# A two-layer transformer: stacks loaded in halves, small TensorE work moved to other positions, and the maxima's transposes in another PSUM bank

**Profile.** One profiled execution on the slowest core, in us unless ns is written; L12 is line 12 of the kernel. 1 busy time (PEld: TensorE's weight loads), 2 busy tenths in 40 slices (PEclk: granted clock), 3 DMA queues, 4 the chain that ended last, 5 costly groups with the idle time before them and its releaser, 6 DMA issues. The chain is left out here.

```text
span 1180.2 us, 37303 instructions
## 1 busy us (share of the span) xinstructions
PE 1130.0 (96%) x13132; PEld 809.1 (69%) x13132; DVE 952.5 (81%) x2399; ACT 815.2 (69%) x1793; POOL 588.1 (50%) x1131
## 2 busy tenths in 40 slices
PE   3999999999999999999999998999999999999995
PEld 2466677677777777777666676777777777777664
DVE  4878888888888888888886777889889998888753
ACT  2278767777777777767766666777777777777672
POOL 4433233232333323233232666777777777777662
PEclk9999999999999999999999999999999999999998
DMA  5865443434434343443424234445454555454400
GB/s 148 215 154 143 101 109 87 114 84 104 101 86 117 89 103 94 94 108 83 115 69 115 71 97 94 111 116 122 119 122 117 128 128 124 112 126 118 98 17 18
DMA packets 113707, 126.06 MB, mean 107 GB/s; under 512 B 15697, under 2 KB 103922, under 8 KB 104306
## 3 DMA queue, kind: packets, MB, share of 16 engines
q1 hardware_dynamic: 113090, 123.41, 43.2%
q10 hardware_dynamic: 432, 0.27, 0.1%
HBM read 84.32 MB, written 37.75 MB: 103 GB/s over the span
## 5 line engine op out<-in xcount | busy, mean ns | idle before, releaser
L593 ACT ACTIVATE probs<-b 128x512 f32<-128x512 f32 x896 | 530.0, 597 | 279.3 <-PE b L1097 275.1
L783 DVE TENSOR_REDUCE negmax<-a 128x2 f32<-128x512 f32 (+1 forms) x896 | 600.8, 682 | 126.4 <-PE a L1074 118.3
L1074 PE MATMUL a<-kstack,qstack 72*128 72x256 bf16 (+1 forms) x2048 | 353.5, 265 | 12.9 <-DMA kstack<-parts_scratch 9.3
L1097 PE MATMUL b<-qstack,kstack 75*128 75x256 bf16 (+1 forms) x2048 | 344.4, 259 | 2.2 <-ACT probs L593 1.8
L1074 PEld LDWEIGHTS a<-kstack,qstack 72*128 72x128 bf16 x2048 | 174.2, 99 | 123.2 <-DVE negmax L783 49.2
L1120 PE MATMUL o<-probs,vpad 128*32 128x256 f32 (+1 forms) x4096 | 246.7, 358 | 2.1 <-POOL probs L461 2.1
L461 POOL TENSOR_SCALAR_AFFINE_SELECT probs<-probs 128x256 f32<-128x256 f32 (+1 forms) x384 | 184.4, 489 | 80.9 <-ACT probs L593 77.8
L1097 PEld LDWEIGHTS b<-qstack,kstack 75*128 75x128 bf16 x2048 | 182.2, 97 | 27.4 <-ACT probs L593 5.3
L472 POOL TENSOR_TENSOR resid<-qk,parts 128x512 f32<-128x512 f32 x64 | 76.1, 1189 | 187.8 <-ACT parts L642 187.7
L1120 PEld LDWEIGHTS o<-probs,vpad 128*32 128x32 f32 x4096 | 109.3, 109 | 81.0 <-issue 16.2
L1071 PE MATMUL a<-mask,ident_bf 128*128 128x256 bf16 (+1 forms) x384 | 119.4, 311 | 2.2 <-DMA kstack<-parts_scratch 2.2
(11 more groups left out here) (137 smaller groups left out, 1684.5 us busy)
## 6 DMA issues: line engine op xcount, KB each, us to landing
qstack<-parts_scratch SPq DMA_DIRECT2D x192, 192.0 KB
kstack<-parts_scratch SPq DMA_DIRECT2D x192, 192.0 KB
parts_scratch<-parts SPq DMA_DIRECT2D x64, 384.0 KB, 2.6
parts_scratch<-parts SPq DMA_DIRECT2D x64, 128.0 KB, 2.5
out_dram<-x_sb SPq DMA_DIRECT2D x32, 128.0 KB, 7.0
x_sb<-in_x_dram SPq DMA_DIRECT2D x7, 512.0 KB, 4.2
qstack<-maxT SPq DMA_DIRECT2D x64, 24.0 KB
w_late<-in_w_late_dram SPq DMA_DIRECT2D x2, 672.5 KB, 5.7
```

The costliest lines, as they stand in the source:

```text
L593: nc.scalar.activation(probs[:, layer.probs_at(it.n, c), :], bank_b[c % 2][:, :], ACT.Exp)\
L783: nc.vector.tensor_reduce(out=negmax[:, it.n % 2, qt, heads[0]:heads[-1] + 1], in_=bank_a[c % 2][:, :].rearrange("p (h k) -> p h k", k=key ...
L1074: mm = nc.tensor.matmul(ps[:, i * keys:(i + 1) * keys], qstack[0:KROWS, it.n, h * T + qt * P:h * T + qt * P + P], kstack[0:KROWS, it.n, h ...
L1097: mm = nc.tensor.matmul(bank_b[c % 2][:, i * nq:(i + 1) * nq], kstack[0:KROWS + MROWS, it.n, h * T + kt * P:h * T + kt * P + P], qstack[0: ...
```

**Timings so far.**

| | before |
|---|---|
| time, median of 3 runs | 1186.52 us (1184.45 to 1187.06) |
| profiled execution | 1181.86 us, span 1180.2 us |
| PE (TensorE) busy | 1130.0 us, 96% |
| DVE (VectorE) busy | 952.5 us, 81% |
| ACT (ScalarE) busy | 815.2 us, 69% |
| POOL (GpSimd) busy | 588.1 us, 50% |

**Task.**

```python
x = L0_attn_x                                      # (32, 256, 128) float32
x = x + _L0_attn_ref(_layernorm(x), ...)           # 16 heads of 8, full softmax attention
x = x + _L0_ffn_ref(_layernorm(x), ...)            # 8 experts of 32; argmin of losses picks an adapter
x = x + _L1_attn_ref(_layernorm(x), ...)           # 16 heads of 8, rotary, causal
x = x + _L1_ffn_ref(_layernorm(x), ...)            # sigmoid(xr @ W_r.T) * (relu(xk @ W_k.T)**2 @ W_v.T)

# attention, of either layer
scores = jnp.einsum('bhqd,bhkd->bhqk', q, k) / sqrt(8)     # (causal: masked above the diagonal)
out = jnp.einsum('bhqk,bhkd->bhqd', softmax(scores), v)
```

**Change tried.** Five things change. The stacks are loaded in two halves (heads 0 to 7, then 8 to 15), each with its own semaphore, with 12 DMAs of half the size instead of 6; scores A wait for the half that they read. In the first half the maxima's transposes go from position 5 to position 2, ahead of the Gram products, and from bank m0 to m1. Also there, the first P*V block goes from position 6 to 5 and the down projection from 15 to 14. In the second half the maxima's transposes go from position 7 to 5, behind the first P*V block, and from m1 to m0, the bank of the values; they wait until the values have been moved out of it. Also there, the projection of the values goes from 4 to 3, ScalarE's move of them from 5 to 4, its move of the maxima from 8 to 6, and the transposes back from 10 to 9. The waits on banks follow.

```diff
--- before.py
+++ after.py
@@ -14,6 +14,7 @@
 NPART = 3
 KROWS = NPART * NPART * HD
 MROWS = NPART
+HALF = H * T // 2
 PIECE = 4
 EPS = 1e-5
 
@@ -100,7 +101,9 @@
         self.qk_ready = sem("qk_ready") if causal else self.qk_moved
         self.part_rounded, self.part_taken, self.parts_ready = (
             sem("part_rounded"), sem("part_taken"), sem("parts_ready"))
-        self.parts_stored, self.stacks_loaded = sem("parts_stored"), sem("stacks_loaded")
+        self.parts_stored = sem("parts_stored")
+
+        self.stacks_loaded = [sem("lower_stacks_loaded"), sem("upper_stacks_loaded")]
         self.v_in_psum, self.v_ready = sem("v_in_psum"), sem("v_ready")
         self.a_scored, self.a_maxed = sem("a_scored"), sem("a_maxed")
         self.msplit_step, self.mparts_ready = sem("msplit_step"), sem("mparts_ready")
@@ -136,6 +139,8 @@
                         self.b_chunks += [(region, ab, kt, range(2), 0), (region, ab, kt, range(2, 4), 0)]
                 self.block_last.append(len(self.b_chunks) - 1)
         self.NA, self.NBC, self.NK = len(self.a_chunks), len(self.b_chunks), len(self.block_last)
+
+        self.weighed_at = {5: 0, 8: 1, 11: 2} if causal else {5: 0, 10: 1, 14: 2}
         self.block_of = [next(k for k in range(self.NK) if self.block_last[k] >= c) for c in range(self.NBC)]
         self.sig = Signals(lambda nm: sem(f"a{index}_{nm}"), causal)
 
@@ -152,20 +157,20 @@
 
 
 AT = (
-    dict(F_GRAM=2, TX=1, LAST_PV=2, F_TX=3, QK=4, TMAX=5, F_LOSS=5, TOUT=7, F_UP=8, TBACK=10,
-         F_H=11, Y=12, V=13, F_DOWN=15, PV_AFTER=3, M_KR=None, M_TX=None, M_V=None,
+    dict(TX=1, TMAX=2, F_GRAM=2, LAST_PV=2, F_TX=3, QK=4, F_LOSS=5, TOUT=7, F_UP=8, TBACK=10,
+         F_H=11, Y=12, V=13, F_DOWN=14, M_KR=None, M_TX=None, M_V=None,
          STATS=2, F_MOMENTS=3, CENTRE=4, COSINES=6, ROPE_SUM=7, F_EXPERT=6, DIVIDE=8, F_UPDATE=9,
          F_STATS=10, F_BIAS=12, UPDATE=13, F_CENTRE=14,
          M_MIXED=None, M_GATE=None, M_CENTRE=None, M_STATS=None,
-         F_HID=0, MOVE_X=2, OUT=3, F_MOVE_X=4, MOVE_Q=5, MOVE_K=6, SWAP=5, MOVE_MAX=6, ROUND1=7, ROUND2=9, MOVE_BACK=10,
+         F_HID=0, MOVE_X=2, MOVE_MAX=2, OUT=3, F_MOVE_X=4, MOVE_Q=5, MOVE_K=6, SWAP=5, ROUND1=7, ROUND2=9, MOVE_BACK=10,
          F_RELU=13, MOVE_V=14, M_ACT=None, M_SQUARE=None, M_MOVE_X=None,
          SPLIT=0, RSTD=3, BIAS=12, SINES=6, REST1=8, REST2=10, F_RSTD=12, M_RSTD=None, M_DELTA=None),
-    dict(TX=0, F_DOWN=1, F_GRAM=1, F_TX=2, M_V=2, LAST_PV=2, QK=3, F_LOSS=3, V=4, TOUT=6, TMAX=7, F_UP=8, M_TX=8,
-         TBACK=10, M_KR=9, F_H=10, Y=11, PV_AFTER=3,
+    dict(TX=0, F_DOWN=1, F_GRAM=1, F_TX=2, M_V=2, LAST_PV=2, QK=3, F_LOSS=3, V=3, TOUT=6, TMAX=5, F_UP=8, M_TX=8,
+         TBACK=9, M_KR=9, F_H=10, Y=11,
          M_STATS=0, STATS=1, F_STATS=1, M_CENTRE=4, F_MOMENTS=2, M_GATE=3, M_MIXED=6, F_EXPERT=4, COSINES=5,
          F_CENTRE=6, DIVIDE=7, ROPE_SUM=8, F_UPDATE=9, CENTRE=9, F_BIAS=11, UPDATE=11,
-         M_SQUARE=0, MOVE_X=1, F_HID=2, OUT=3, F_MOVE_X=3, SWAP=4, MOVE_Q=4, MOVE_K=4, MOVE_V=5, MOVE_MAX=8,
-         M_MOVE_X=9, ROUND1=9, MOVE_BACK=10, M_ACT=10, ROUND2=11, F_RELU=11,
+         M_SQUARE=0, MOVE_X=1, F_HID=2, OUT=3, F_MOVE_X=3, SWAP=4, MOVE_Q=4, MOVE_K=4, MOVE_V=4, MOVE_MAX=6,
+         M_MOVE_X=9, ROUND1=9, MOVE_BACK=9, M_ACT=10, ROUND2=11, F_RELU=11,
          REST2=0, M_DELTA=1, F_RSTD=4, SPLIT=3, SINES=5, RSTD=6, M_RSTD=2, REST1=10, BIAS=11),
 
     dict(dict.fromkeys(("TX", "F_DOWN", "F_GRAM", "F_TX", "LAST_PV", "QK", "F_LOSS", "V", "TOUT", "TMAX", "F_UP",
@@ -174,7 +179,7 @@
                         "F_MOVE_X", "SWAP", "MOVE_Q", "MOVE_K", "MOVE_V", "MOVE_MAX", "ROUND1", "MOVE_BACK", "ROUND2",
                         "F_RELU", "REST2", "F_RSTD", "SPLIT", "SINES", "RSTD", "REST1", "BIAS")),
          M_STATS=0, M_MIXED=1, M_CENTRE=3, M_GATE=4, M_DELTA=0, M_RSTD=1, M_SQUARE=0, M_ACT=2, M_MOVE_X=4,
-         M_KR=1, M_V=2, M_TX=3, PV_AFTER=3),
+         M_KR=1, M_V=2, M_TX=3),
 )
 
 
@@ -323,16 +328,16 @@
             return bank_a[0] if S.table() == 2 else mt
 
         def max_bank(S):
-            return (m0 if S.kind() == 0 else m1)[0:NPART * H, 0:T // 2].bitcast(BF16)
+            return (m1 if S.kind() == 0 else m0)[0:NPART * H, 0:T // 2].bitcast(BF16)
 
         block = ctx.enter_context(nc.Block())
 
         @block.sync
         def _(sp):
-            def stack_rows(n, first):
+            def stack_rows(n, first, half):
 
                 ap = scratch[n, first, :, :]
-                return bass.AP(ap.tensor, ap.offset, [[H * T, NPART * HD], [1, H * T]])
+                return bass.AP(ap.tensor, ap.offset + half * HALF, [[H * T, NPART * HD], [1, HALF]])
 
             def load_stacks(it):
                 sig = it.layer.sig
@@ -350,13 +355,17 @@
 
                 last = it.before(1)
                 if last:
-                    sp.wait_ge(last.layer.sig.stacks_loaded, last.count(16 * NLOADS))
-                    sp.sem_inc(apart, 1)
-                for third in range(NPART):
-                    rows = slice(third * NPART * HD, (third + 1) * NPART * HD)
-                    sp.dma_start(qstack[rows, it.n, :], stack_rows(it.n, 0)).then_inc(sig.stacks_loaded, 16)
-                    sp.dma_start(kstack[rows, it.n, :], stack_rows(it.n, NPART + third))\
-                        .then_inc(sig.stacks_loaded, 16)
+                    for loaded in last.layer.sig.stacks_loaded:
+                        sp.wait_ge(loaded, last.count(16 * NLOADS))
+                        sp.sem_inc(apart, 1)
+                for half in range(2):
+                    heads = slice(half * HALF, (half + 1) * HALF)
+                    for third in range(NPART):
+                        rows = slice(third * NPART * HD, (third + 1) * NPART * HD)
+                        sp.dma_start(qstack[rows, it.n, heads], stack_rows(it.n, 0, half))\
+                            .then_inc(sig.stacks_loaded[half], 16)
+                        sp.dma_start(kstack[rows, it.n, heads], stack_rows(it.n, NPART + third, half))\
+                            .then_inc(sig.stacks_loaded[half], 16)
 
             def carry_max(it):
                 sig = it.layer.sig
@@ -391,8 +400,9 @@
 
                 old = it.before(4)
                 if old:
-                    sp.wait_ge(old.layer.sig.stacks_loaded, old.count(16 * NLOADS))
-                    sp.sem_inc(apart, 1)
+                    for loaded in old.layer.sig.stacks_loaded:
+                        sp.wait_ge(loaded, old.count(16 * NLOADS))
+                        sp.sem_inc(apart, 1)
                 for slot, first, count in ((0, 0, 2 * NPART), (2 * NPART, NPART, NPART - 1)):
                     sp.dma_start(scratch[it.n, slot:slot + count, :, :].rearrange("a p t -> p a t"),
                                  parts[:, first:first + count, :]).then_inc(sig.parts_stored, 16)
@@ -1056,9 +1066,9 @@
         def _(pe):
             def score_a(it, c):
                 layer, sig = it.layer, it.layer.sig
-                if c == 0:
-                    pe.wait_ge(sig.stacks_loaded, it.count(16 * NLOADS))
                 qt, heads, keys = layer.a_chunks[c]
+                if qt == 0 and heads[0] % (H // 2) == 0:
+                    pe.wait_ge(sig.stacks_loaded[heads[0] // (H // 2)], it.count(16 * NLOADS))
 
                 last = it.before(1)
                 if c >= 2:
@@ -1158,6 +1168,8 @@
                     pe.wait_ge(qk_weights_loaded, 32)
                 pe.wait_ge(sig.xnT_ready, it.count())
 
+                if S.kind() == 0 and S.item(CARRY):
+                    pe.wait_ge(S.item(CARRY).layer.sig.maxT_ready, S.item(CARRY).count())
                 m1_free_of_hidden(S)
                 m1_free_of_update(S)
                 if it.before(1) and it.before(1).place() < 8:
@@ -1171,14 +1183,13 @@
                 if it.place() == 0:
                     pe.wait_ge(v_weights_loaded, 16)
 
-                if S.kind() == 0:
-                    if S.item(DONE):
-                        pe.wait_ge(S.item(DONE).layer.sig.normed, S.item(DONE).count())
-                    pe.wait_ge(sig.maxT_ready, it.count())
-                else:
-                    m0_free_of_ffn(S)
-                    if S.mix(-3):
-                        pe.wait_ge(m_xnT_ready, S.mix(-3).count())
+                if S.item(PROJECT):
+                    pe.wait_ge(S.item(PROJECT).layer.sig.xnT_ready, S.item(PROJECT).count())
+                m0_free_of_ffn(S)
+                if S.kind() == 0 and S.item(DONE):
+                    pe.wait_ge(S.item(DONE).layer.sig.normed, S.item(DONE).count())
+                if S.mix(-3):
+                    pe.wait_ge(m_xnT_ready, S.mix(-3).count())
                 for t in range(NT):
                     mm = nc.tensor.matmul(m0[:, t * P:(t + 1) * P], xnT[:, it.n, t * P:(t + 1) * P],
                                           layer.w["wv"][:, :], start=True, stop=True)
@@ -1186,24 +1197,20 @@
 
             def transpose_max(it, S):
                 sig = it.layer.sig
```

(33 more changed lines are left out.)

**Outcome.** Change in run time: +3.0%.

The changed kernel takes 1222.53 us (median; 1220.85 to 1225.92) against 1186.79 us for the kernel before on the same chip: a ratio of 1.0302, 95% interval 1.0275 to 1.0330, slower by 36 us. The prediction said 1201 us, 1184 to 1214.

The account below looks back on a forecast made before the run. The prediction took TensorE as the limit in the second half, busy 339.92 of 340 us. Its terms summed as 1186.5 + 25 - 6 - 3 = 1202.5; it said 1201 us, range 1184 to 1214.

Parts of the forecast that it names:

- The main cause: Second half: TensorE waits for the values' bank before the maxima's transposes; 0.8 us a step, 31 steps, +25 us.
- my chain of exponential, swap and move: Second half, ScalarE: values moved at about 811.8, while P*V ends at 810.8, so TensorE waits 1.0 us.
- hidden waits and a cheaper place: Second half: 0.2 us taken off the 1.0 us wait, for hidden waits and a cheaper place of the transposes.
- The step that failed: First half: down projection goes behind P*V, first P*V joins the losses; 0.2 us a step, 32 steps, -6 us.
- merged TensorE work: First half: down projection at position 14 behind P*V, first P*V with the losses; estimated gain 0.2 us a step.
- The start: First stacks halved: of the first scores' 9.35 us DMA wait about 3 us may go; -3 us.

**Why the prediction was wrong in size and right in direction.**

The forecast was 1201 us, 14 us slower; measured were 1222.5 us, 36 us slower (ratio 1.0302, 1.0275 to 1.0330).

**The main cause, predicted: in the second half TensorE stands still for the values, once a step.** The maxima's transposes were put into the values' bank behind the first P*V block, 0.79 us after that block's start; the values leave the bank only when ScalarE has done an exponential, the 1.21 us swap and the 0.44 us move. With the second half put back as before, and all else of the change kept, the kernel took 1197.75 us: 24.8 of the 36 us. The trace after has 28 such waits, 31.8 us in total. (Taking this wait away by another order did not give the time back; that is told below.) The Trainium skill, "PSUM — Partial Sum Buffer", section "Engine vs sequencer instructions", says that ScalarE's queue is strictly first in, first out. The trace agrees: the values' product began at 832.96 and lasted 0.61 us, and its move, behind the exponential and the swap, began only at 836.00.

**The size of this term came out right, 25 against 24.8 us, by two errors that cancel.** I had 0.8 us a step over 31 steps. The wait by my chain of exponential, swap and move was 1.0 us and is 1.20 us. The chain itself came out: from the exponential's start the move ends after 2.30 us (834.15 to 836.45) where I had 2.29, and the P*V block begins after 0.45 us where I had 0.44. But P*V holds TensorE for 0.79 us and not for the 0.86 us that I added, and 0.14 us passes from the end of the move to the transposes' start. The 0.2 us that I took off for hidden waits and a cheaper place is 0.12 to 0.2 us (1.20 us of wait, a step longer by 1.08 us, or by 1.00 us against a kernel that has the halved loads too). So a step costs 1.0 us, not 0.8; but 31 steps were too many: those at the crossing, where the pipeline goes from layer 0 to layer 1, and those in the drain, where it empties, lose less, or nothing. That the two cancel is luck.

**The step that failed: the first half.** I forecast -6 us, -0.2 us a step from merged TensorE work, and gave the transposes' move to position 2 no term at all, without a reason. The runs show +15.4 us: with the second half as before, which leaves the halved loads and the first half's changes, the kernel took 1197.75 us, with the halved loads alone 1182.35 us. This term is off by 21 us, and so is the whole forecast (my terms add up to 1202.5 us, measured were 1222.5). The step went from 18.64 to 19.07 us.

The cause is two moves that I did not look at together. In the trace before, the split maxima are written 2.72 us after the start of the step's last scores A, and TensorE is free of position 2's scores 2.9 us after it: the transposes at position 2 would have come just in time. But the down projection, 0.58 us of TensorE work, stood in between, and the change moved it from position 15 to 14, ahead of those scores. That left the split no less long (2.74 us), so TensorE waits 0.60 us. With the down projection alone put back at 15 the wait is gone, the step is 18.49 us and the kernel 1209.11 us, 13.4 us less. The gain I forecast is there in such a step: 18.49 against 18.64 us, 0.15 us where I said 0.2 (the down projection was to be part of it; its move gave nothing). In sum it is hardly there: the first three steps after the start, which hold no down projection yet, wait 0.45 us each even so and take 2.1 us longer than before, and the 25 steps together took 457.8 us against 458.3.

**The start, predicted; the size of its gain is in part open.** I said about 3 us from loading the stacks in halves. With only that changed the first scores A came at 24.1 instead of 27.5 us and the kernel took 1182.35 us against 1187.03 (ratio 0.9956, 0.9936 to 0.9975), 4.7 us less. A wait of 2.18 us for stacks near the end went too. Where the rest of the 4.7 us comes from is not shown: the two profiled executions are of equal length, as the one of the kernel before was 5 us under its median and the other ran at a lower clock at the crossing. The Trainium skill, "Perfetto Trace Analysis", section "DMA Optimizations", says that splitting DMAs into smaller chunks may allow some to start sooner. The trace agrees in that the first half of the stacks could be used 3.4 us sooner; in the steady steps nothing waits for these loads, and the second half's step is 0.08 us longer with them. The longer step was seen at position 2, where the upper heads' scores now have a second wait; that this wait is its cause was not tested.

**The three together.** Each of these kernels has one group of changes more than the one before it, so the differences add up to the whole by construction: halved loads -4.7, first half +15.4, second half +24.8, together 35.5 us. Of the first half's 15.4 us, 13.4 go with the down projection. The other 2.0 us are near the scatter of the medians; the waits of 0.45 us in the first steps are part of them, and the rest stays open.

**What the prediction did not see, and what cannot be fixed by the order alone.** I took the values' move for the problem. With that move put ahead of the swap the wait for the values was gone and the kernel still took 1216.70 us, 6 us less and not the 30 that I expected of it. The swap then came later, VectorE waited 0.72 us for it, its maxima stood behind, and TensorE lost 0.64 us waiting for a maximum. Nearly half of the loss has another source: the values' product was put ahead of position 4's scores, which delays ScalarE's exponential and all behind it by the product's 0.44 us. Moving only the product back behind the scores took the step from 16.45 to 16.02 us; moving only the product and its copy one position forward, with the transposes left at position 7, took it from 15.67 to 16.12 us and the kernel from 1197.75 to 1213.99 us. (The 1213.99 us were taken on another chip, on which the kernel before took 1.6 us less.) So of the second half's 1.00 us a step, 0.45 us come from the earlier values and 0.55 us from the transposes at position 5 that wait for them, in this order of the two changes.

**What to carry to other kernels.**

When one engine is full and fed by in-order queues, price a move by what it does to the distance between a result's start and its first reader. Where the reader comes just in time, work taken out of that stretch comes back as a wait (here 0.58 us of work out, 0.60 us of wait in), and work put in front of it can delay the readers behind. Give every move a term, and check two moves together, not each against the old trace. When a wait is removed by reordering a shared queue, name the next reader of that queue first; here the 1.2 us wait went to 0.9 us of others, not to nothing.

**What the runs showed of the hardware that I had not expected.**

From the end of ScalarE's copy to the start of the TensorE instruction that it releases 0.14 us passed (836.45 to 836.59), from GpSimd's to TensorE's 0.26 us (404.93 to 405.19). I had counted neither. TensorE's busy time hides short waits: in the stretch from 860 to 1060 us the kernel with the values early and the transposes at position 7 shows 196.47 us of 200 busy, and 14 of the 149 mask products that 12.4 steps hold have no record there, about 3 us at 0.22 us each, so that hardly any idle time is left; its steps are 3.4% longer all the same (16.12 against 15.59 us). The length of a step between markers was the better measure.

And one wait cost more than its length. In the kernel before TensorE stood still for 2.18 us until 1116.30, and from 1118 to 1122 us its granted clock was 0.57 of full speed, mostly at the lower of its two levels of 1.2 and 2.4 GHz: a P*V block of the second half that elsewhere takes 0.86 us took 1.51 us. With the loads in halves there was no such wait, the same stretch had a granted clock of 1.00, and the step took 14.51 instead of 18.49 us; in all the changed kernels it took 14.4 to 14.5 us. But this gain of 4.0 us was not kept: the kernel with the halves alone ran at a granted clock of 0.50 from 1160 to 1180 us, the one before at 0.73, and over the whole drain it was only 1.8 us shorter.
